# Order of the key maxima in a full-attention slot, and where the base sums of the wave layer are added

**Profiler page.** The page is one execution under the profiler, slowest core; times in us unless marked ns, Lnnn a source line. Parts: engine busy times, 40 slices in busy tenths (PEclk is TensorE's granted clock), DMA queues, the critical chain, the costliest instruction groups (busy, mean ns, idle before and its releaser), DMA issues. The chain is left out here.

```text
span 5271.1 us, 89471 instructions
## 1 busy us (share of the span) xinstructions
PE 4720.5 (90%) x37946; PEld 2843.4 (54%) x37946; DVE 2909.1 (55%) x5719; ACT 2202.3 (42%) x3549; POOL 1125.9 (21%) x724
## 2 busy tenths in 40 slices
PE   7979996999999999999999999748884799999897
PEld 3468885566666666666654444324442444444565
DVE  5767774555555555555520000578887676776350
ACT  5734442444444444444421111355551266666421
POOL 0155553011011011100000000057774100000021
PEclk9989998999999999999999999879997799999898
DMA  2221111000000000000020000223330222200123
GB/s 92 108 91 52 48 52 50 7 7 22 13 7 10 26 10 7 22 7 7 4 89 0 0 0 0 75 89 109 109 103 6 48 39 39 39 1 1 59 84 111
DMA packets 74738, 217.01 MB, mean 41 GB/s; under 512 B 12904, under 2 KB 25264, under 8 KB 65280
## 3 DMA queue, kind: packets, MB, share of 16 engines
q1 hardware_dynamic: 72816, 207.26, 12.8%
q0 software_dynamic: 1536, 4.20, 0.2%
HBM read 146.77 MB, written 64.66 MB: 40 GB/s over the span
## 5 line engine op out<-in xcount | busy, mean ns | idle before, releaser
L1489 DVE CUSTOM_DVE_ANT_0 ma_prob<-ma_ring,ma_mask 128x400 f32<-128x400 f32 (+1 forms) x1024 | 527.4, 572 | 261.8 <-PE ma_ring L1595 261.8
L1993 DVE TENSOR_REDUCE fa_part<-fa_ring 128x1 f32<-128x512 f32 x768 | 491.6, 685 | 170.6 <-PE fa_ring L2079 153.0
L1934 ACT ACTIVATE fa_prob<-fa_ring 128x512 f32<-128x512 f32 (+1 forms) x832 | 449.3, 598 | 245.3 <-PE fa_ring L2101 245.1
L1502 DVE COPY ma_PT<-ma_ring 128x512 f32<-128x512 f32 x512 | 341.9, 689 | 284.2 <-PE ma_ring L1605 283.9
L1415 POOL TENSOR_SCALAR ma_diag<-ident,ma_rtotal 128x128 f32<-128x128 f32 x256 | 150.3, 606 | 1534.1 <-DVE ma_rtotal L1507 1418.1
L1605 PE MATMUL ma_ring<-ident,ma_prob 128*128 128x128 f32 (+1 forms) x3328 | 461.8, 280 | 6.7 <-ACT ma_prob L1448 6.7
L1619 PE MATMUL ma_pv<-ma_PT,ma_V 128*64 128x256 f32 (+1 forms) x3328 | 457.8, 393 | 0.0
L2331 PE MATMUL ffn_mid<-ffn_hid,ffn_h 128*128 128x512 f32 x1024 | 441.5, 593 | 9.7 <-DVE ffn_hid L2295 6.3
L1605 PEld LDWEIGHTS ma_ring<-ident,ma_prob 128*128 128x128 f32 (+1 forms) x3328 | 357.2, 141 | 163.6 <-issue 105.1
L1595 PE MATMUL ma_ring<-ma_K,ma_Q 64*128 64x400 f32 (+1 forms) x2048 | 416.0, 524 | 0.0
L1448 ACT ACTIVATE ma_prob<-ma_prob,ma_neg 128x1601 f32<-128x1601 f32 x256 | 414.6, 1621 | 0.0
(11 more groups left out here) (399 smaller groups left out, 8040.6 us busy)
## 6 DMA issues: line engine op xcount, KB each, us to landing
gd_rows<-gp_tile SPq DMA_DIRECT2D x16, 1024.0 KB, 4.2
gd_c_vg<-gd_rows SPq DMA_DIRECT2D x16, 1024.0 KB
scst_Bs<-scan_rows SPq DMA_DIRECT2D x64, 256.0 KB, 3.5
moe_w<-in_moe_w SPq DMA_DIRECT2D x16, 1024.0 KB
ma_w<-in_ma_w SPq DMA_DIRECT2D x32, 384.0 KB, 3.1
fa_keys<-scst_key SPq DMA_DIRECT2D x48, 256.0 KB, 3.5
fa_K<-fa_keys SPq DMA_DIRECT2D x24, 400.5 KB, 17.8
gd_rows<-gp_gate SPq DMA_DIRECT2D x16, 512.0 KB, 5.1
```

The lines of the kernel that those rows point to most:

```text
L1489: nc.vector.tensor_tensor_reduce(prob[:, u % 2, t, h, k0:k0 + width], bank("S", u, t, n, h)[:, 0:width], mask[:, b % 2, half * 2 + t, k0:k ...
L1502: nc.vector.tensor_copy(PT[0:n, (u * KT + kt) % NPT, :, :], bank("T", u, kt)[0:n, :].rearrange("p (h q) -> p h q", h=2)).then_inc(dve_take ...
L1934: nc.scalar.activation(prob[0:n, (u * KT + kt) % PROBS, j, :], bank("scores", u, kt, j)[0:n, :], ACT.Exp, scale=SCALE).then_inc(p_ready, 1)
L1993: ins = nc.vector.tensor_reduce(part[:, u % 2, t, j, n:n + 1], src[:], AX, ALU.max)
```

**Starting point.**

| | us |
|---|---|
| median of two timed runs | 5286.36 |
| the runs | 5288.55, 5284.18 |
| the profiled execution, its own time | 5273.39 |
| its span in the trace | 5271.1 |
| TensorE busy in the span | 4720.5 (90%) |
| VectorE busy | 2909.1 (55%) |
| ScalarE busy | 2202.3 (42%) |
| GpSimd busy | 1125.9 (21%) |
| 768 maxima over whole chunks on VectorE (L1993) | 491.6 |
| 832 exponentials on ScalarE (L1934) | 449.3 |

**Task.**

```python
# end of the scan layer (x is normalised first; then)
x = x + y @ W_out + b_out                  # y: state-space scan over 16 states
...
sol = (0.1 * du).reshape(b, s, d) @ W_so + b_so
return x + sol                             # added to the residual stream by the caller

# full attention: 16 heads of 16, 512 queries, 1601 keys, 4 batches
x = x + xattn(layernorm(x), ctx, ctx, ...) # softmax(q k^T / 4) v, then W_o, b_o
```

**Patch.** In the first half of a slot, the second chunk is now made after both score tiles are complete, and it comes behind the first chunk in the ring, so that the two lie in adjacent banks (the ring is one tensor of seven banks). VectorE takes both maxima in one instruction, unless the pair straddles the end of the ring or holds the rest. In the second half each chunk is taken ahead of its score tile. The matmuls of two rest chunks are interleaved, and stand behind the score tiles of their half.

The additions of xa and b_so to x are split by batch. Those of batches 0 to 2 move into the scan's steps 6 and 12 of the next batch, on GpSimd; those of batch 3 stay in the wave layer, beside its layer norm. b_so is loaded with the scan's weights.

```diff
-        ring = [s.ps(f"ring{k}", [P, 512]) for k in range(RING)]
+        banks = s.ps("banks", [P, RING, 512])
+        ring = [banks[:, k] for k in range(RING)]
...
         def take_half(then, half, ahead):
             for e in range(2):
+                if ahead and half:
+                    take("chunk", *ahead[2 * half + e])
                 if then:
                     take("scores", *then, 2 * half + e)
-                if ahead:
+            for e in range(2):
+                if ahead and not half:
                     take("chunk", *ahead[2 * half + e])
...
+            def two_chunks(u, i):
+                j, t, n = CHUNK[i]
+                at = turn["chunk", u, i] % RING
+                if at + 1 == RING or n == NKB - 1:
+                    chunk(u, i)
+                    chunk(u, i + 1)
+                    return
+                await_made(dve, "chunk", u, i + 1)
+                nc.vector.tensor_reduce(part[:, u % 2, t, j:j + 2, n], banks[:, at:at + 2, :], AX, ALU.max).then_inc(vec_taken, 2)
...
-                    for of, i in chunks_of(u, slot):
-                        chunk(of, i)
+                    ahead = chunks_of(u, slot)
+                    if ahead:
+                        two_chunks(*ahead[0])
+                        chunk(*ahead[2])
+                        chunk(*ahead[3])
...
-            def rest_chunk(u, i):
+            def rest_chunks(both):
                 for tile in range(TB):
                     for part in range(2):
+                        for u, i in both:
...
                 j = 2 * half
+                beside = mine if half else mine[0:1]
                 for part in range(2):
                     for e in range(2):
+                        if whole and e < len(beside):
+                            if part == 0:
+                                await_bank("chunk", *beside[e])
+                            ins = chunk_part(*beside[e], part)
+                            if part == 1:
+                                ins.then_inc(chunk_ready, 1)
                         if then:
                             if part == 0:
                                 await_bank("scores", *then, j + e)
                             score_part(*then, j + e, part)
-                        if mine and part == 0:
-                            await_bank("chunk", *mine[e])
-                            if not whole:
-                                rest_chunk(*mine[e]).then_inc(chunk_ready, 1)
-                        if whole:
-                            ins = chunk_part(*mine[e], part)
-                            if part == 1:
-                                ins.then_inc(chunk_ready, 1)
...
                     for e in range(2):
                         score_part(*then, j + e, 2).then_inc(scores_ready, 1)
+                if whole and not half:
+                    await_bank("chunk", *mine[1])
+                    chunk_part(*mine[1], 0)
+                    chunk_part(*mine[1], 1).then_inc(chunk_ready, 1)
+                if mine and not whole:
+                    await_bank("chunk", *mine[0])
+                    await_bank("chunk", *mine[1])
+                    rest_chunks(mine)
...
+            def add_base(b, half):
+                if half == 0:
+                    pool.wait_ge(added, TB * (b + 1))
+                else:
+                    pool.wait_ge(base_steps, b + 1)
+                rows = c.x[:, TB * b:TB * b + TB, :]
+                term = xa[:, TB * b:TB * b + TB, :] if half == 0 else b_so[:].unsqueeze(1).broadcast_to([P, TB, D])
+                last = nc.gpsimd.tensor_tensor(rows, rows, term, ALU.add)
+                if half == 0:
+                    last.then_inc(base_steps, 1)
...
                     inputs(g + 2)
+                b, n = divmod(g, NS)
+                if b >= 1 and n in BASE_STEPS:
+                    add_base(b - 1, BASE_STEPS.index(n))
...
         def add_rows(pool):
-            nc.gpsimd.tensor_tensor(c.x[:], c.x[:], xa[:], ALU.add).then_inc(based, 1)
+            rows = c.x[:, NT - TB:, :]
+            nc.gpsimd.tensor_tensor(rows, rows, xa[:, NT - TB:, :], ALU.add).then_inc(based, 1)
+            pool.wait_ge(based, 1)
+            nc.gpsimd.tensor_tensor(rows, rows, b_so[:].unsqueeze(1).broadcast_to([P, TB, D]), ALU.add).then_inc(based, 1)
...
-                if b == 0:
-                    pool.wait_ge(based, 1)
-                    pool.wait_ge(loaded, LOADS)
-                    nc.gpsimd.tensor_tensor(c.x[:], c.x[:], b_so[:].unsqueeze(1).broadcast_to([P, NT, D]), ALU.add).then_inc(based, 1)
```

More of the change, by code:

```diff
@@ L2080, in chunk_part @@
                                         start=(part == 0), stop=(part == 1))
-            def rest_chunk(u, i):
[L2084 to L2087, removed]
+            def rest_chunks(both):
                 for tile in range(TB):
                     for part in range(2):
-                        ins = nc.tensor.matmul(bank("chunk", u, i)[:, tile * w:(tile + 1) * w], Q[rows, u % QS, part, tile * P:(tile + 1) * P],
-                                               K[rows, b % 2, g, k0:k0 + w], start=(part == 0), stop=(part == 1))
-                return ins
+                        for u, i in both:
+                            b, g = UNITS[u]
+                            j, t, n = CHUNK[i]
+                            k0, w = KEYS[n][0], WIDTHS[n]
+                            rows = slice(j * FQ, (j + 1) * FQ)
+                            ins = nc.tensor.matmul(bank("chunk", u, i)[:, tile * w:(tile + 1) * w],
+                                                   Q[rows, u % QS, part, tile * P:(tile + 1) * P], K[rows, b % 2, g, k0:k0 + w],
+                                                   start=(part == 0), stop=(part == 1))
+                            if tile == TB - 1 and part == 1:
+                                ins.then_inc(chunk_ready, 1)
             def score_part(u, kt, j, part):
@@ L2184, in _ @@
             pe.wait_ge(first_keys, KEY_LOADS)
-            for i in range(CHUNKS):
+            for i in range(0, CHUNKS, 2):
                 await_bank("chunk", 0, i)
+                await_bank("chunk", 0, i + 1)
                 if CHUNK[i][2] < NKB - 1:
-                    chunk_part(0, i, 0)
-                    chunk_part(0, i, 1).then_inc(chunk_ready, 1)
+                    for part in range(2):
+                        for at in (i, i + 1):
+                            ins = chunk_part(0, at, part)
+                            if part == 1:
+                                ins.then_inc(chunk_ready, 1)
                 else:
-                    rest_chunk(0, i).then_inc(chunk_ready, 1)
+                    rest_chunks([(0, i), (0, i + 1)])
             make_query(1)
@@ L2387, in selective_scan, with scan_channels @@
         xa = s.sb("xa", [P, NT, D])
+        b_so = s.sb("bso", [P, D])
         norms_loaded = s.sem("norms_loaded")
-        scan_channels(nc, c, xa, ln, norms_loaded)
-        waves(nc, c, xa, ln)
-def scan_channels(nc, c, xa, ln, norms_loaded):
+        scan_channels(nc, c, xa, ln, norms_loaded, b_so)
+        waves(nc, c, xa, ln, b_so)
+def scan_channels(nc, c, xa, ln, norms_loaded, b_so):
     with Scope(nc, "scan") as s:
@@ L2406, in scan_channels, with scan_inputs @@
         parts = s.sb("parts", [LOW + DBC, B, T], F32R)
-        scan_inputs(nc, c, xa, ln, norms_loaded, kept, neg_a, wout, pick, dt, dtx, parts, b_rows, wk, bk, wv)
-        scan_steps(nc, c, xa, kept, neg_a, wout, pick, dt, dtx, parts, b_rows, wk, bk, wv)
-def scan_inputs(nc, c, xa, ln, norms_loaded, kept, neg_a, wout, pick, dt, dtx, parts, b_rows, wk, bk, wv):
+        scan_inputs(nc, c, xa, ln, norms_loaded, kept, neg_a, wout, pick, dt, dtx, parts, b_rows, wk, bk, wv, b_so)
+        scan_steps(nc, c, xa, kept, neg_a, wout, pick, dt, dtx, parts, b_rows, wk, bk, wv, b_so)
+def scan_inputs(nc, c, xa, ln, norms_loaded, kept, neg_a, wout, pick, dt, dtx, parts, b_rows, wk, bk, wv, b_so):
     with Scope(nc, "scin") as s:
@@ L2428, in scan_inputs @@
         loaded = s.sem("loaded")
-        LOADS = 15 * 16
+        LOADS = 16 * 16
         def loads(sp):
@@ L2439, in loads @@
             sp.dma_start(wv[:], c.dram["fa_wv"]).then_inc(loaded, 16)
+            sp.dma_start(b_so[:], c.dram["wave_bso"].partition_broadcast(P)).then_inc(loaded, 16)
             sp.wait_ge(norms_loaded, 16)
@@ L2713, in _, with scan_steps @@
                 nc.gpsimd.tensor_tensor(x, pair(dt[:, i // 2], i), x, ALU.mult)
-def scan_steps(nc, c, xa, kept, neg_a, wout, pick, dt, dtx, parts, b_rows, wk, bk, wv):
+def scan_steps(nc, c, xa, kept, neg_a, wout, pick, dt, dtx, parts, b_rows, wk, bk, wv, b_so):
     with Scope(nc, "scst") as s:
@@ L2767, in scan_steps @@
         added = s.sem("added")
+        base_steps = s.sem("base_steps")
         block = s.block()
         G = B * NS
+        BASE_STEPS = (6, 12)
         SP_DONE = 16
@@ L3060, in _, with waves @@
             project_out(B - 1)
-def waves(nc, c, xa, ln):
```

(10 more changed lines are left out.)

**Predicted.** In full attention TensorE was taken to set the pace, with a wait in every slot. Gains of 44 + 8 + 8 + 3 - 4 = 59 us, 1.1%, gave 5228 us, between 5190 and 5268.

**Effect.** The edit saved 0.9% of the run time.

The changed kernel took 5241.06 us (median of two runs, 5237.80 and 5244.31) where the kernel before took 5286.36 us: a ratio of 0.991, 95% interval 0.9891 to 0.993, about 45 us less.

The account below looks back on a forecast made before the run.

Parts of the forecast that it names:

- the chain: Full attention: TensorE's second chunk waits for the maximum of the second half's leading chunk, then two passes before the values product.
- the largest term: Full attention: each slot gains about 0.25 us, not the whole 0.46 us stall; about 44 us over some 178 slots.
- the expected loss of 4 us: Scan: six additions of about 2.4 us move in and may hold up VectorE, 4 us back.
- the end of the maximum: Attention slot: the leading chunk's maximum ends near 4306.04, 0.19 us before the old release at 4306.23.
- the late chunk's two passes: Attention slot, behind the release: TensorE needs only two passes, estimated at 0.5 us, where 0.67 us passed before.
- The joint maximum: Attention: shortens VectorE's work a little, which has 0.58 us of idle time per slot anyway.
- The interleaved rest chunks: Attention: may give half a microsecond in 15 slots, 8 us.
- the large addition that holds up VectorE: Wave layer: a 0.69 us VectorE instruction took 9.18 us during GpSimd's 9.78 us b_so addition; removal gives about 8 us.
- The layer norm: Wave layer's layer norm: three quarters of the other addition leave it, 3 us.
- The strongest way to the other side: Attention: late chunk alone on its row group lengthens 178 slots by say 0.2 us; with the rest, 5310 us.

**Why the prediction was right or wrong.**

Full attention goes in slots, each with a first and a second half; a half makes two score tiles, whose exponentials ScalarE takes, and two chunks, whose maxima VectorE takes, in a ring of seven PSUM banks. The main cause of the gain: the second chunk of a slot's first half (the late chunk, as it is now made last) no longer waits for an exponential on ScalarE but for a maximum on VectorE, because the ring's order was changed so that the maximum's bank is the one seven uses back. With that order a slot takes 3.15 us, without it 3.29 us. With the old ring order, each score tile issued ahead of its chunk as that order has it, and the maxima taken one by one, but all else of the change, the kernel took 5259.97 us; with the new order and the maxima one by one, 5240.51 us. Over the 206 slots that is 723.44 against 702.67 us, 20.8 us, about half of the gain. With the new order and the late chunk back in its old place beside the score tiles the kernel took 5240.30 us, and a slot 3.16 us: the place is worth 0.01 us. The rest is the new handling of the rest chunks (the last 65 keys, 10.3 us) and the large addition that left the wave layer (8.6 us).

The forecast was 5228 us with 5190 to 5268 us as its range, and 59 us of gain; measured were 5241 us and 45 us. The direction was right, the time lies in the range, and the chain was the one that it described (second half, maximum, late chunk, product with the values). That the total came within 14 us is in part luck: the largest term came out at half its forecast, and the expected loss of 4 us that did not come and 2 us more from the rest chunks made up for a part of that. Term by term:

- A steady slot was to gain 0.25 us, 44 us in all over 178 slots. This is the term that was mis-sized: 153 slots gained 0.14 us each, 21.7 us, three more as much besides what the clock cost them, and in 21 slots with chunks other work sets the length and nothing was gained. Within the slot two steps were off. The forecast set the end of the maximum, 4306.04, against the release, 4306.23, as 0.19 us; but a start lags about 0.05 us behind the end of the instruction that frees the bank, behind the exponential and behind the maximum alike (medians over the slots of 3.29 and of 3.15 us), so that the release moved only from 1.64 to 1.51 us after the second half's start, 0.13 us. And the late chunk's two passes were put at 0.5 us, where 0.67 us stood before; they took 0.66 us. The remainder of 0.17 us that this step counted on did not exist. The two steps as forecast would even make 0.36 us; the forecast's 0.25 us does not follow from them.
- Why two passes of one chunk take as long as the four-wide rest of a half can be read from the starts in the trace of the kernel with the new ring order and the chunk in its old place on TensorE. Sets of 32-row matmuls follow each other 0.23 us apart (4298.81 to 4299.04), but the second set comes 0.34 us after the first, behind the product with the values, which uses all 128 rows (4298.47 to 4298.81), and behind a wait for a bank (4299.99 to 4300.33), and the product comes 0.33 us after the last set (4300.33 to 4300.66). Two sets and the step to the product make 0.67 us, whether a set holds one matmul or four. The Trainium skill says in "TensorEngine Tiling (Array Packing)", Key Properties, that a change of tiling mode drains TensorE. The 0.33 us ahead of the product stand at a change from 32 rows to 128, but the 0.34 us behind the wait do not, so that no run here shows the drain to be the cause.
- The joint maximum of two chunks in one instruction was taken as nearly worthless, since VectorE idles in every slot. Right: with the two maxima apart the kernel took 5240.51 us, and the 206 slots 702.67 us against 702.36 us.
- The interleaved rest chunks were to give 8 us, half a microsecond in 15 slots. They gave 10.3 us, 0.7 us in each of 14 slots and 0.45 us in one, and as much with the old ring order (10.7 us). Whether the interleaving or the place behind the score tiles does it is open.
- In the wave layer 8 us were forecast for the large addition that holds up VectorE, and 8.6 us were measured (97.0 to 88.4 us). With the additions put back whole and the attention changed, the wave layer took 97.0 us again. VectorE's instruction lasted as long as GpSimd's: it began 1.2 us after it and ended 0.6 us behind it. The Trainium skill's "SBUF — State Buffer" has in Who interferes with whom that VectorE's `tensor_scalar` can take the port pair that it shares with GpSimd, and that whoever issues first gets the pair for the whole instruction, while the other is blocked. The trace of before agrees, with 9.18 us beside 0.69 us.
- The layer norm was to give 3 us and gave 1.1 us (18.8 to 17.7 us): only one instruction group in it had been slowed, 4.01 us against 2.67 us.
- The scan was to lose 4 us to the six additions. It lost next to nothing: 465.2 us with them, 464.6 us in the kernel that has the changed attention and the additions in their old place. GpSimd stands idle for about 0.68 us in a usual step of 6.45 us, waiting for a scan; a step with an addition of 2.36 us took 8.03 us, and the two behind it 5.70 and 5.72 us without that idle time, so that nearly all of the addition went into waits. The scans themselves kept their 1.197 us.

What the rows show adds up to 21.7 + 10.3 + 8.6 + 1.1 = 42 us, against 45 us measured; the interval of the ratio allows 37 to 58 us. Two differences between the traces are not in that sum, and their cause is open. TensorE's clock fell in three attention slots of before alone, 4.7 us. And in all five traces of changed kernels the scan's input stage is longer, by 11.9 us after the change, and its 64 steps too, by 5 us. A loss of these 17 us in every execution would leave 25 to 30 us of gain, less than the 37 us at the interval's lower end, so it can't be a fixed cost of the change in full. The strongest way to the other side, a late chunk that lengthens the slot by 0.2 us, did not come: the way from the release to the product took 0.66 us where 0.67 us went before. Its own figures make 5307 us rather than the 5310 us it was put at (5286 + 36 - 15).

**What to carry to other kernels.**

In a ring of buffers, which buffer a step waits for is a choice of the order in which the uses are taken, and it can be changed without moving any work; put the buffer that is freed first where the loop waits. When a stall is removed, follow the loop through to the wait that comes next, and compare release with release, not an instruction's end with a release. An instruction made cheaper on an engine that idles in every turn of the loop gave nothing here, and GpSimd's additions cost least where they fell into its own waits and VectorE's instructions kept their time beside them.

**What the runs showed of the hardware.**

VectorE's maximum over two adjacent banks at once took 1.226 us (median), against 0.680 us for one: reading across the border between two banks cost nothing extra, and saved 0.13 us of a pair's 1.36 us.

TensorE's granted clock fell in the middle of a busy attention stage in the execution of before, to 0.57 or 0.58 in three windows of 4 us, each right behind a slot with rest chunks, and each time the slot was some 1.6 us longer than its like; TensorE had been granted 1.00 in the slot ahead of the first. In the scan's input stage it was 0.63 and 0.59 over 40 us after the change, where it had 0.83 before in the first half of that stretch, and the stage was 11.9 us longer. With one trace of before, neither can be put down to the execution or to the change. Differences of this size between two profiles have to be looked up by stage, and in more than one profile of either kernel, before they are put down to an edit.
